# Gathering every tile of edge rows with GpSimd instead of fetching 68 of them row by row with SyncE and ScalarE

**Trace summary.** One profiled execution on the slowest core, in us unless ns is written; L12 is line 12 of the kernel. 1 busy time (PEld: TensorE's weight loads), 2 busy tenths in 40 slices (PEclk: granted clock), 3 DMA queues, 4 the chain that ended last, 5 costly groups with the idle time before them and its releaser, 6 DMA issues. The chain is left out here.

```text
span 9643.7 us, 103197 instructions
## 1 busy us (share of the span) xinstructions
PE 4811.4 (50%) x18494; PEld 3700.9 (38%) x18494; DVE 5168.3 (54%) x18154; ACT 1742.1 (18%) x5242; POOL 5806.8 (60%) x6089
## 2 busy tenths in 40 slices
PE   2333359544444444445555546767645555633223
PEld 2233247433333233333333335555445545532223
DVE  5645459555544455455767766666644444443333
ACT  3222237200000000003455433333300000100000
POOL 5666679665555565554666646666456666256555
PEclk8666579776777667666676665555567777755555
DMA  3322235211112111111111122222133333211111
GB/s 87 70 67 70 68 89 142 75 44 43 43 42 50 42 43 43 42 41 49 47 47 47 47 58 70 70 70 72 53 85 89 90 89 91 62 42 44 40 41 49
DMA packets 509932, 591.27 MB, mean 61 GB/s; under 512 B 134139, under 2 KB 402275, under 8 KB 509268
## 3 DMA queue, kind: packets, MB, share of 16 engines
q0 software_dynamic: 181216, 378.30, 14.1%
q1 hardware_dynamic: 315066, 202.79, 7.4%
q10 hardware_dynamic: 13002, 3.54, 0.2%
HBM read 496.25 MB, written 88.30 MB: 61 GB/s over the span
## 5 line engine op out<-in xcount | busy, mean ns | idle before, releaser
L2238 POOL DMA_INDIRECT ARENA<-TAB,ARENA x1572 | 1492.6, 949 | 1088.8 <-issue 434.5
L1658 PE MATMUL PS<-RB,ARENA 128*128 128x256 f32 x4796 | 1471.8, 469 | 1317.0 <-issue 1014.0
L1658 PEld LDWEIGHTS PS<-RB,ARENA 128*128 128x128 f32 x4796 | 1092.9, 237 | 1693.0 <-issue 1190.2
L995 DVE TENSOR_TENSOR RA<-RA,PS 128x256 f32 x1612 | 666.8, 414 | 1223.7 <-remote 751.1
L2238 POOL DMA_INDIRECT ARENA<-TABN,IDX x820 | 777.1, 948 | 554.8 <-issue 218.7
L2238 POOL DMA_INDIRECT ARENA<-TABM,RC x764 | 724.0, 948 | 634.5 <-issue 212.6
L2217 POOL DMA_INDIRECT ROWD<-RB,ARENA x830 | 831.6, 1002 | 439.6 <-issue 256.1
L2251 POOL DMA_INDIRECT ARENA<-TABQ,ARENA x806 | 762.4, 946 | 486.9 <-issue 226.6
L995 DVE TENSOR_TENSOR RB<-RB,PS 128x128 f32 x1660 | 468.1, 282 | 745.6 <-remote 495.1
L978 DVE TENSOR_SCALAR RB<-IOTA,ARENA 128x256 f32<-128x256 f32 x1612 | 713.1, 443 | 101.2 <-ACT RA L1986 43.4
L2260 POOL DMA_INDIRECT ARENA<-TABG,IDX x560 | 544.4, 972 | 340.8 <-issue 150.0
(11 more groups left out here) (449 smaller groups left out, 10564.2 us busy)
## 6 DMA issues: line engine op xcount, KB each, us to landing
RC<-in_edge_attr_dram SPq DMA_DIRECT2D x830, 64.0 KB
ARENA<-ROWD SPq DMA_DIRECT2D x201, 264.0 KB
RB<-KRD SPq DMA_DIRECT2D x52, 512.0 KB
RA<-KRD SPq DMA_DIRECT2D x52, 512.0 KB
ARENA<-TAB,ARENA POOLq DMA_INDIRECT x1572
ARENA<-TAB SPq DMA_DIRECT2D x1280, 0.5 KB
ARENA<-TAB ACTq DMA_DIRECT2D x1280, 0.5 KB
RC<-TAB ACTq DMA_DIRECT2D x1280, 0.5 KB
```

What stands on the lines that cost most here:

```text
L995: v.tensor_tensor(sl, sl, sums_of(k, weighted), ALU.add).then_inc(s_ad, 1)
L1658: m = t_.matmul(sums_of(t, wide), rows, ramp, start=True, stop=True)
L2238: p.indirect_dma_start(place, None, table, bass.IndirectOffsetOnAxis(ap=idx[:, t:t + 1], axis=0)).then_inc(s_ring[t // 4 % 12], 16)
```

**Timings so far.**

| | before |
|---|---|
| time of unprofiled runs | 8033.09 us (8032.04 to 8039.93) |
| span of the profiled execution | 9643.7 us |
| mean granted TensorE clock | 0.661 |
| GpSimd busy | 5806.8 us (60%) |
| VectorE busy | 5168.3 us (54%) |
| TensorE busy | 4811.4 us (50%) |
| ScalarE busy | 1742.1 us (18%) |
| HBM traffic over the span | 61 GB/s |

**Task.**

```python
def _wgc_layer(h, W, rel_w, heads, rels, tails):      # run three times
    msg = rel_w[rels][:, None] * h[tails]
    agg = jax.ops.segment_sum(msg, heads, num_segments=N_ENT) + h
    return jnp.tanh(agg @ W)
...
out = jax.ops.segment_sum(alpha[:, None] * x[tails], heads, num_segments=N_ENT)   # scores
...
h = (x @ W).reshape(n, H, C)                       # attention layer over 8 heads
msg = h[src] * alpha[:, :, None]
out = jax.ops.segment_sum(msg, dst, num_segments=n)
...
x_nei = x @ w_nei_W.T                              # mean layer
msg = x_nei[src] + edge_attr @ w_edge_W.T
out = jax.ops.segment_sum(msg, dst, num_segments=n)
...
msg = jnp.where((edge_types == 0)[:, None], m_data, m_ctrl)   # typed layer
agg = jax.ops.segment_sum(msg, dst, num_segments=X.shape[0])
```

**Modification.** The four `fetch` calls of SyncE and ScalarE go, with the lists of the tiles they took and their buffers; `gathers` of GpSimd issues an indirect DMA for every tile. The tables of row places (computed by VectorE, written to DRAM and read back by SyncE) and the extra slots of the typed pass, with the VectorE operations that put them into the slot table, go too. The number of slots and all else stay.

```diff
-FETCH_EVERY = 80
...
-        FE = FETCH_EVERY
-        SP_TILES, ACT_TILES, SP_TYPED, ACT_MEAN, ACT_TYPED = (range(FE - 3, NT0, FE), range(FE - 1, NT0, FE), range(FE - 3, NTT, FE), range(FE - 1, NTL, FE),
-                                                              range(FE - 1, NTT, FE))
-        FETCH = {SUM0 + 1: (SP_TILES, ACT_TILES), SUM0 + 2: (SP_TILES, ACT_TILES), MEAN: (range(0), ACT_MEAN), TYPED: (SP_TYPED, ACT_TYPED)}
...
-        def fetch(e, k, tiles, table):
-
-            regs, flat = [], table.rearrange("n d -> (n d)").bitcast(U8)
-            for i, t in enumerate(tiles):
-                s, _, place = fetched(k, t)
-                row, col = divmod(place_row(k, t), NTB)
-                if i >= 2:
-                    t2 = tiles[i - 2] if k < TYPED else last_step(tiles[i - 2])
-                    e.wait_ge(s_mm, fours_before[k] + t2 // 4 + 1)
-                for r in range(128):
-                    if r % 16 == 0:
-                        for g in regs:
-                            e.free_register(g)
-                        regs[:] = [e.alloc_register(f"f{k}_{t}_{r + j}") for j in range(16)]
-                        e.load(regs, WTAB[1 + row:2 + row, col * 128 + r:col * 128 + r + 16], bass_reorder=False)
-                    b = e.snap(regs[r % 16], donate=True, min_val=0, max_val=512 * (table.shape[0] - 1))
-                    e.dma_start(place[r:r + 1, :].bitcast(U8), flat[bass.ds(b, 512)].rearrange("(a b) -> a b", a=1)).then_inc(s, 16)
...
                     rows = RG0[:, t % SLOTS0, 0:128] if i == SUM0 else GD[:, t % SLOTS, :]
-                    if t in fetched_in(i):
-                        s_fetched, count, rows = fetched(i, t)
-                        t_.wait_ge(s_fetched, count)
...
-                    place = GT[:, slot_of(t), :] if i == TYPED else GD[:, t % SLOTS, :]
-                    if t not in fetched_in(i):
-                        p.indirect_dma_start(place, None, table, bass.IndirectOffsetOnAxis(ap=idx[:, t:t + 1], axis=0)
-                                             ).then_inc(s_ring[t // 4 % 12], 16)
+                    place = GT[:, t % 64, :] if i == TYPED else GD[:, t % SLOTS, :]
+                    p.indirect_dma_start(place, None, table, bass.IndirectOffsetOnAxis(ap=idx[:, t:t + 1], axis=0)
+                                         ).then_inc(s_ring[t // 4 % 12], 16)
...
-                fetch(s_, SUM0 + layer + 1, SP_TILES, TAB[layer + 1])
...
-            fetch(s_, TYPED, SP_TYPED, TAB3)
```

More of the change, by code:

```diff
@@ L139, in program @@
         KRD = dram("KRD", (NTB * 128, 128), BF16)
-        PLD = dram("PLD", (NTB * 12, 128), I32)
         (iW1, iW2, iW3, iEN, iRE, iGW, iSS, iNE, iED, iDA, iCO, iSE) = range(12)
@@ L203, in program @@
         s_out_t, s_out_v, s_out = sem("out_t"), sem("out_v"), sem("out_put")
-        s_pld = sem("row_places")
         def edges(ap):
@@ L264, in program @@
         GD = GR[:, 0:SLOTS * 128].rearrange("p (a d) -> p a d", d=128)
-        FROW = [GR[:, 4608:4736], RC[:, 0:128], GR[:, 4736:4864], RC[:, 128:256]]
-        FROW_MEAN = [RC[:, 2816:2944], RC[:, 2944:3072]]
         GT = ARENA[:, 0:73 * 128].rearrange("p (a d) -> p a d", d=128)
@@ L269, in program @@
         RST = RTI
-        TILE, SLOT, SLOTI = ST[:, 592:599], ST[:, 600:607], SI[:, 33:40]
+        TILE, SLOTI = ST[:, 592:599], SI[:, 33:40]
         LAST_OH = RA[:, 0:46 * 128].rearrange("p (a b) -> p a b", b=128)
-        PLACES = AD3[:, :, :].rearrange("p a b -> p (a b)").bitcast(I32)
         ACC = RA[:, 0:NW * WN]
@@ L367, in program @@
         ROW_TILES = (0, NT0, NT0, NT0, NT0, NL1, NTL, NTT)
-        FE = FETCH_EVERY
-        SP_TILES, ACT_TILES, SP_TYPED, ACT_MEAN, ACT_TYPED = (range(FE - 3, NT0, FE), range(FE - 1, NT0, FE), range(FE - 3, NTT, FE), range(FE - 1, NTL, FE),
-                                                              range(FE - 1, NTT, FE))
-        FETCH = {SUM0 + 1: (SP_TILES, ACT_TILES), SUM0 + 2: (SP_TILES, ACT_TILES), MEAN: (range(0), ACT_MEAN), TYPED: (SP_TYPED, ACT_TYPED)}
-        PL_SRC, PL_MEAN, PL_TYPED = 0, 4 * NTB, 6 * NTB
@@ L375, in fetched_in @@
-        def fetched_in(k):
-            return [t for tiles in FETCH.get(k, ()) for t in tiles]
-        def gathered(k, q):
[L380 to L393, removed]
+        def gathered(k, q):
+            return min(4, ROW_TILES[k] - 4 * q)
@@ L395, in last_step @@
         def last_step(t):
             return t + NTL - NTT
[L399 to L407, removed]
@@ L524, in _ @@
             v.memset(work2, 1.0).then_inc(prep.sem, prep.one())
-            v.memset(PLACES[:, 0:10 * NTB], 0).then_inc(prep.sem, prep.one())
             for b in range(1, NW):
@@ L778, in pos_b @@
                 v.tensor_tensor(POSI[:, 16 * c:16 * c + 16], RT2, DUMPC[:, 16 * c:16 * c + 16], ALU.add).then_inc(s_pos, 1)
[L780 to L786, removed]
             pos_a(0)
@@ L849, in slot_table @@
                 own_done(late)
[L850 to L861, removed]
+                v.tensor_scalar(SLOTI, SLOTI, 63, None, ALU.bitwise_and).then_inc(late.sem, late.one("slots"))
             def decode_late(dst_f, rows, sh, mask):
@@ L908, in _ @@
                     columns(I3C, (6, 7), 12)
-                    own_done(cols)
-                    row_places(TYPED, I3C, late.sem, late.one)
-                    late.at["typed_places"] = late.n
                     slot_table()
@@ L917, in _ @@
                     columns(IAC, (6, 7), 16)
-                    own_done(cols)
-                    row_places(MEAN, IAC, late.sem, late.one)
-                    late.at["mean_places"] = late.n
                     v.tensor_copy(DSTC, EXT[:, :, 1]).then_inc(late.sem, late.one("dst"))
@@ L960, in ordered_pass @@
                 v.wait_ge(s_ext, 3 * -(-NT0 // 4))
-                row_places(SUM0 + 1, IDX0, s_ext, lambda: 1)
             def sum_pass(i, acc, tab, key, weighted=False, own_terms=False, also=None):
@@ L1647, in sum_pass @@
                     rows = RG0[:, t % SLOTS0, 0:128] if i == SUM0 else GD[:, t % SLOTS, :]
-                    if t in fetched_in(i):
-                        s_fetched, count, rows = fetched(i, t)
-                        t_.wait_ge(s_fetched, count)
                     ramp = first_one_hot(t) if i == SUM0 else one_hot(t, wide)
                     if i == TYPED:
-                        w = window(t_, slots, SLOTTAB, t, 68)
+                        w = window(t_, slots, SLOTTAB, t, 64)
                         if t >= 784:
@@ L1986, in _ @@
                     a_.activation(ACC[:, a:b], PS[g % 4][:, 0:b - a], ACT.Tanh).then_inc(s_acc, 1)
[L1987 to L1990, removed]
             for g in range(13):
@@ L2118, in _ @@
                     turned(2, g - 1, HT)
-            a_.wait_ge(s_tab, TAB_PUT["n"])
-            fetch(a_, MEAN, ACT_MEAN, TAB2)
             for g in range(8):
@@ L2132, in _ @@
                 a_.activation(AG[:, a:b], PS[4 + g % 4][:, 0:b - a], ACT.Copy).then_inc(s_self, 1)
-            a_.wait_ge(s_tabm[0], 16 * 4)
-            a_.wait_ge(s_tabm[1], 16 * 3)
-            fetch(a_, TYPED, ACT_TYPED, TAB3)
         @block.gpsimd
@@ L2324, in _ @@
             s_.wait_ge(s_krd, 16)
[L2326 to L2335, removed]
             def late_puts(c):
@@ L2347, in late_puts @@
                     s_.dma_start(SLOTTAB, TSL.rearrange("b p -> (b p)").rearrange("(a n) -> a n", a=1)).then_inc(s_wtab, 16)
-                    s_.wait_ge(late.sem, late.at["typed_places"])
-                    put_places(TYPED)
                 if c == 8:
@@ L2356, in late_puts @@
                 elif c == 11:
-                    s_.wait_ge(late.sem, late.at["mean_places"])
-                    put_places(MEAN)
-                    load_places(PL_MEAN, 6, 32)
                     s_.wait_ge(cols.sem, 18)
@@ L2387, in put_rows @@
                 s_.dma_start(table.rearrange("(t p) d -> p t d", p=128)[:, k0:k1, :], src_v[:, k0:k1, :]).then_inc(s, 16)
-            s_.wait_ge(s_ext, 3 * -(-NT0 // 4) + 2)
-            put_places(SUM0 + 1)
-            load_places(PL_SRC, 4, 64)
             for layer in range(2):
@@ L2396, in _ @@
                     put_rows(TAB[layer + 1], HF, k0, k1, s_tab)
-                s_.wait_ge(s_pld, 80)
-                s_.wait_ge(s_tab, TAB_PUT[f"h{layer + 1}"])
-                fetch(s_, SUM0 + layer + 1, SP_TILES, TAB[layer + 1])
             for g in range(7):
@@ L2448, in _ @@
                 s_.dma_start(T3v[:, k0:k1, :], STAGE[g % 2][:, 0:k1 - k0, :]).then_inc(s_tabm[g % 2], 16)
-            s_.wait_ge(s_tabm[0], 16 * 4)
-            s_.wait_ge(s_tabm[1], 16 * 3)
-            fetch(s_, TYPED, SP_TYPED, TAB3)
             for g in range(6):
```

**After the run.** Slower: a run takes 0.81% more time than it did.

The changed kernel takes 8101.64 us (median of 4 runs, 8100.37 to 8106.34), the kernel before 8035.76 us beside it (8032.04 to 8039.93). The ratio is 1.0081, with a 95% interval of 1.0066 to 1.0095: 66 us slower, between 53 and 76.

The account below looks back on a forecast made before the run. The prediction took GpSimd's serial issue of gathers to bound the four changed passes: 85 us added for 68 gathers, 20 us back for late fetched tiles, 65 us slower, 8098 us. The range was 8010 to 8125 us.

Parts of the forecast that it names:

- its largest term: In GpSimd's serial stream over the four changed passes, 68 more gathers at 1.25 us each add 85 us.
- The small terms: Beside the gathers: nothing for place tables and slot corrections removed from VectorE and SyncE, 20 us back for late fetched tiles.
- I count nothing: Place tables and slot corrections on VectorE and SyncE were done under other stages, so removing them was counted as nothing.
- only the first fetched tile of each pass comes late: In each of four passes TensorE's first fetched tile comes some 5 us late; removing the fetches gives 20 us back.
- a row of 0.75 us: On the fetching queues a row takes about 0.75 us unprofiled, so a tile is there within its 97.5 us.
- The way to the other side: Row fetches late unprofiled too: a third of GpSimd's 489 us waits, 163 us, goes, 85 come; 7955 us; chance faster 0.18.
- The prediction's doubt about that profile: The profiled span is 1610.6 us over unprofiled time; recording should stretch a fetch's thousands of small register and issue instructions most.

**Why the prediction held, and where two of its steps were wrong.**

Forecast were 8098 us, 65 us more than before; measured were 8101.6 us, 66 us more. The total was right, and so was its largest term. The small terms were not, and that they nearly cancelled was luck. Traces are compared below by the changed kernel's (8100.7 us) and a second recording of the kernel before, which spans 8036.8 us.

**The main cause: 68 more gathers in a serial stream.** The changed kernel is slower because GpSimd, which sets the pace of the four passes, issues 68 more gathers one after the other. The prediction said so and put 68 x 1.25 = 85 us on them. The spans from first to last gather grew by 82.2 us in all (48.3 for 40, 12.2 for 10, 21.7 for 18), 1.21 us a gather. With the 68 gathers left out of the changed kernel, and nothing in their place, the span fell from 8100.7 to 8017.4 us, 1.22 us a gather (1.25 us by the unprofiled runs). In both kernels TensorE waits over 1200 us for gathers while GpSimd waits under 90 us for TensorE. The Trainium skill, "Perfetto Trace Analysis", section "DMA Optimizations", says that balancing DMAs over the engines that can issue them may help where making the descriptors is the bottleneck. The kernel before did that, and here it was worth these 82 us, less what the place table below took back.

**Failed: "I count nothing" for the place tables.** The fetches need tables of the rows' addresses, which VectorE computes and SyncE writes to DRAM and reads back. The prediction took them as done under other stages. The table for the second and third sum was not. SyncE wrote it to DRAM right in front of the node table of the second sum (issued at 1593.45 us, read back at 1609.85 us, node table from 1610.17 us). Without it the first gather of that sum starts 22.8 us earlier, at 1599.6 in place of 1622.4 us, and in the kernel with the gathers left out at 1600.9 us. Some 17 us of this are the table's: between the same point ahead of it, ScalarE's first write of the nodes, and the first gather lie 15.3 us in the changed kernel, and 33.0 us in the kernel that keeps all fetches but doesn't read them. The rest, 5 to 6 us, is that this point itself came earlier (1584.3 against 1589.7 us); over the kernels with fetches it scatters from 1584.4 to 1597.4 us. Whether the typed and the mean table, which are written during the first stage, cost anything is open: GpSimd's gathers of that stage end at 1184.1 and 1187.7 us in the two traces without tables, and at 1186.3 to 1197.2 us in five with them. Moving only SyncE's read-back behind the node table won nothing (8037.6 us beside 8039.6, ratio 0.9988 to 1.0006): a piece of the node table then landed 14.5 us after its issue, 3.3 us with no place table. So it is the transfer of 128 x 28 single integers, and not only the engine's wait for it. The Trainium skill, "DMA: Bandwidth & Descriptors", section "Two DMAs through the same engine are not ordered", says that within one queue of one DMA engine descriptors start in order though they overlap. The later landing fits that, but no run here tells it from DMA engines kept busy by the small pieces. A kernel that keeps the fetches and sends the place table another way, or much earlier, was not run.

**Failed: "only the first fetched tile of each pass comes late", 20 us back.** It was worked out from a row of 0.75 us, which was judged from a stretched recording. A row takes 0.40 us: 128 rows in 51.2 us, with 97.5 us to do it in. With all fetches kept but TensorE neither waiting for them nor reading them the kernel took 8044.8 us beside 8044.4; with the first fetched tile of each queue and pass gathered instead it took 8.4 us more (2 to 16), the price of seven gathers. In the second recording of the kernel before TensorE waits once for a fetched tile, for 1.9 us. The 20 us that were put on lateness came out nearly right by luck: the place table, which was counted as nothing, cost about as much.

**The way to the other side.** It rested on the 489 us that GpSimd waited for TensorE in the profile before, of which a third was to be there unprofiled. In a second recording of the same kernel these waits are 33.9 + 25.0 us, less than after the change (51.8 + 33.0), and the 622.5 us of waits that the profile put down to `remote` are gone. The prediction's doubt about that profile was sound (its span was 1610.6 us over the unprofiled time), and it was right to give the way a small chance. Its reason, that recording stretches the many small instructions of a fetch most, is not borne out: the unchanged kernel, recorded again, spans 8036.8 us. What stretched the first recording is open.

The sum as it should have been: 82 us for the gathers, some 17 us back for the place table. With the 5 to 6 us by which the changed kernel's trace was ahead at that point, and 4 to 5 us in the stages between, these are 64 us between the two spans, and 66 between the medians. Neither of the small terms is more than traces differ among themselves (the longest stretch between two passes takes 2293.4 to 2300.9 us in the seven traces).

**What to carry to other kernels.**

Where one engine's serial issue sets the pace, an item moved to an idle queue is worth the whole interval of that issue (here 1.21 to 1.25 us each), as long as the queue has it there in time; read that from who waits for whom, not from busy shares. Then look at what the move needs beside itself: a small table in 4-byte pieces, written on the queue that carries the next large transfer and just ahead of it, took back about a fifth of the gain, and moving the wait without moving the transfer changed nothing. And where a profiled span is far over the unprofiled time, record once more before a number is taken from it.

**What the runs showed of the hardware that was not expected.**

- A row fetch with its address from a register costs SyncE or ScalarE 0.40 us (51.2 us for 128, table loads among them), a third of the 1.25 us in which GpSimd issues a gather of 128 rows.
- The traffic of the row fetches cost the gathers nothing that can be seen: with as many gathers, the passes (second and third sum, mean, typed) took 2002.3, 1024.8 and 970.1 us without it, and 1999.2, 1023.9 and 972.4 us with it.
- A write of 128 x 28 single integers to DRAM, 14 KB, took 16.4 us from its issue to that of its read-back. The node table of 3.2 MB, with no such write ahead of it, was issued within 10.6 us, and its first gather started 13.0 us after its first issue; issued right behind such a write, that took 27.5 us.
- One recording of a kernel can be stretched throughout: 9643.7 us against 8036.8 us for the same code, with `remote` waits of some 2.4 us (622.5 us in 255 in the four passes with fetches, and 139.2 us in 52 in the pass of the scores, which has none) among the gathers, and rows at 0.97 us (124.39 us for 128) in place of 0.40 us.
